# Slot placement on GpSimd in three parts, three parked batches issued by GpSimd, and the split of the maxima in two-tensor operations

## What was changed

`place` becomes three functions. `place_slots` stays where `place` was, in batch 0 at unit 2; the spare rows are computed in batch 1 at unit 10 and the experts' tile table in batch 2 at unit 10. The scatters are spread over 79 units in place of 76, and those of the spare rows start three units later. The q, k and v of batches 13 to 15 are parked by GpSimd's DMA queue behind `split(2)`, each on a semaphore of its own, and no longer by SyncE behind `write_rows(2)`. The split of the maxima keeps the positive maxima and uses a maximum of a tensor with itself in place of the scalar multiplication and the copy; the rows of ones beside k become -1.

```diff
@@ -152,6 +152,9 @@
         s_gpad = sem("s_gpad")
         s_ones = sem("s_ones")
         ROWS = 16 * 2 * SPLITS
+        LATE = 13
+        s_late_qk = [sem(f"s_late_qk{i}") for i in range(NB - LATE)]
+        s_late_v = [sem(f"s_late_v{i}") for i in range(NB - LATE)]
         CONSTANTS = 16 * 14
         s_x = [sem(f"s_x{i}") for i in range(LN_GROUPS)]
         s_dve, s_pool = sem("s_dve"), sem("s_pool")
@@ -317,6 +320,20 @@
 
             eng.wait_ge(s_rows[g % 2], ROWS * (g // 2 + 1))
 
+        def qk_parked(eng, g):
+
+            if g < LATE:
+                eng.wait_ge(s_park_qk[g % 3], 16 * (g // 3))
+            else:
+                eng.wait_ge(s_late_qk[g - LATE], 16)
+
+        def v_parked(eng, g):
+
+            if g < LATE:
+                eng.wait_ge(s_park_v[(g - 1) % 3], 16 * ((g - 1) // 3 + 1))
+            else:
+                eng.wait_ge(s_late_v[g - LATE], 16)
+
         def has_qk(b):
             return b + 3 < NB
 
@@ -337,10 +354,10 @@
         PACE = 8
 
         def scatter_unit(t):
-            return 8 + 76 * t // TILES
+            return 8 + 79 * t // TILES
 
         def spare_unit(k):
-            return 84 + k // 2
+            return 87 + k // 2
 
         def gather_unit(g):
             return UNITS * MOE1 + PACE * g + 2
@@ -467,19 +484,16 @@
             write_max(0, 0)
             read_max(0, 0)
             write_rows(2, 1, 0, first_parts[2])
-            for g in range(13, NB):
-                park_qk(g)
-                park_v(g)
 
             def body(b, i, par, moe):
                 if has_qk(b):
                     sp.wait_ge(s_part, 8 * (b + 3))
-                    sp.wait_ge(s_park_qk[(b + 3) % 3], 16 * ((b + 3) // 3))
+                    qk_parked(sp, b + 3)
                     settle(sp)
                     sp.dma_start(qk_f[:, :, :].rearrange("p s t -> p (s t)"), qk_d[b + 3]).then_inc(s_qk_in, 16)
                 if has_next(b):
                     sp.wait_ge(s_v, b + 1)
-                    sp.wait_ge(s_park_v[b % 3], 16 * (b // 3 + 1))
+                    v_parked(sp, b + 1)
                     settle(sp)
                     sp.dma_start(v_f[:, :], v_d[b + 1]).then_inc(s_v_in, 16)
                 if moe:
@@ -598,7 +612,7 @@
                         pool.tensor_tensor(w, w, picks[0], ALU.subtract).then_inc(s_gpool, 1)
                 pool.tensor_tensor(pair_b, picks[0], picks[1], ALU.add).then_inc(s_pick, 1)
 
-            def place():
+            def place_slots():
 
                 in_tile, total, tmp = wide[0], wide[1], wide[1]
                 pool.wait_ge(s_ranked, 3)
@@ -631,8 +645,10 @@
                     link(pool.tensor_tensor(tmp, picks[k], rank, ALU.mult))
                     over_experts(col[4 + k], v3(tmp))
                     link(pool.tensor_scalar(slots[:, k, :], col[4 + k], 1.0, 0.0, ALU.mult, ALU.add))
-
                 link(pool.tensor_tensor(first_spare, sums[:, 1, p:p + NE], count, ALU.subtract))
+
+            def place_spares():
+
                 link(pool.tensor_tensor(first_spare, base, first_spare, ALU.subtract))
                 j, at = spare_j[:, 0:SPARE], xT[1][:, 3 * NE:3 * NE + SPARE]
                 for e in range(NE):
@@ -640,6 +656,8 @@
                     link(pool.tensor_scalar(mark, j, first_spare[:, e:e + 1], count[:, e:e + 1], ALU.is_ge, ALU.mult))
                     link(pool.tensor_tensor(at, at if e else j, mark, ALU.add))
                 link(pool.tensor_scalar(spare[:, :], at, 1.0, 0.0, ALU.mult, ALU.add))
+
+            def place_tiles():
 
                 marks, n = wide[1], ETILES
                 for e in range(NE - 1):
@@ -737,7 +755,7 @@
 
 
             pool.memset(zeros, 0.0).then_inc(s_zset, 1)
-            pool.memset(mT[0:32, :], 1.0).then_inc(s_kones, 1)
+            pool.memset(mT[0:32, :], -1.0).then_inc(s_kones, 1)
 
             def blank(i):
                 link(pool.memset(v_s[i][:, :, :], 0.0))
@@ -755,6 +773,12 @@
             route()
             pool.wait_ge(s_ones, 2)
             split(2, first_f[2], first_parts[2])
+            for g in range(LATE, NB):
+                pool.wait_ge(s_qf, g + 1)
+                pool.wait_ge(s_kf, g + 1)
+                pool.dma_start(qk_d[g], qk_out[g % 3].rearrange("p s t -> p (s t)")).then_inc(s_late_qk[g - LATE], 16)
+                pool.wait_ge(s_v_f, g + 1)
+                pool.dma_start(v_d[g], v_outs[(g - 1) % 3]).then_inc(s_late_v[g - LATE], 16)
 
             def body(b, i, par, moe):
                 if b == 0:
@@ -784,11 +808,15 @@
                     if u == 2 and has_next(b):
                         place_v(b + 1)
                         if b == 0:
-                            place()
+                            place_slots()
                     if u == 6 and has_qk(b):
                         split(b + 3)
                     if u == UNITS // 2:
                         add_bias(b)
+                    if (b, u) == (1, 10):
+                        place_spares()
+                    if (b, u) == (2, 10):
+                        place_tiles()
                 if moe:
                     place_v(b + 1)
                     split(b + 3)
@@ -879,11 +907,11 @@
                         act.wait_ge(s_part, 8 * 3)
                     if b == 0 and u == 1:
                         rows_written(act, 1)
-                        act.wait_ge(s_park_qk[2], 16 * 4)
+                        qk_parked(act, 14)
                     if b == 0 and u == 3:
                         rows_written(act, 2)
                     if b == 0 and u == UNITS // 2:
-                        act.wait_ge(s_park_qk[0], 16 * 5)
+                        qk_parked(act, 15)
                     for half in range(2):
                         act.wait_ge(s_st, 2 * UNITS * b + 2 * u + half + 1)
                         if UNITS * b + u >= CH and half == 0:
@@ -1216,12 +1244,11 @@
 
                 part = [mparts[:, :, HEADS * i:HEADS * (i + 1)] for i in range(SPLITS)]
                 dve.wait_ge(s_mx, 4 * HEADS * (g + 1))
-                dve.tensor_scalar(part[0], mx[:, :, :], -1.0, None, ALU.mult).then_inc(s_mp, 1)
+                dve.tensor_tensor(part[0], mx[:, :, :], mx[:, :, :], ALU.max).then_inc(s_mp, 1)
                 dve.wait_ge(s_mp, 4 * g + 1)
-                dve.scalar_tensor_tensor(out=mr[:, :, :], in0=mx[:, :, :], scalar=-1.0, in1=part[0], op0=ALU.mult,
-                                         op1=ALU.subtract).then_inc(s_mp, 1)
+                dve.tensor_tensor(mr[:, :, :], mx[:, :, :], part[0], ALU.subtract).then_inc(s_mp, 1)
                 dve.wait_ge(s_mp, 4 * g + 2)
-                dve.tensor_copy(part[1], mr[:, :, :]).then_inc(s_mp, 1)
+                dve.tensor_tensor(part[1], mr[:, :, :], mr[:, :, :], ALU.max).then_inc(s_mp, 1)
                 dve.wait_ge(s_mp, 4 * g + 3)
                 dve.tensor_tensor(part[2], mr[:, :, :], part[1], ALU.subtract).then_inc(s_mp, 1)
 
@@ -1246,7 +1273,7 @@
                     dve.reciprocal(rden[:, first:c + 1, :], src[:, :, :, HD]).then_inc(s_rd, n)
                     dve.wait_ge(s_rd, CH * b + c + 1)
                     if b == 0 and first == 0:
-                        dve.wait_ge(s_park_v[2], 16 * 5)
+                        v_parked(dve, 15)
                     dve.tensor_tensor(att[:, first:c + 1, :].rearrange("p c (h e) -> p c h e", e=HD),
                                       src[:, :, :, 0:HD],
                                       rden[:, first:c + 1, :, None].to_broadcast([P, n, HEADS, HD]),
```

## What the kernel has to compute

```python
xn = (x - mean) / sqrt(var + 1e-5)
q, k, v = split((xn @ Wqkv.T + bqkv).reshape(b, n, 16, 24))
attn = softmax(q @ k.T / sqrt(8)) @ v @ Wo.T + bo
gates = softmax(xn @ gate_w + gate_b); topk_vals, topk_idx = top_k(gates, 2)
h = gelu(xn @ w1 + b1); h = gelu(h @ w2 + b2)          # for each of 8 experts
expert_out = h @ w3 + b3
out = x + attn + sum(topk_vals * expert_out[topk_idx])
```

## The kernel as it stood

| | before |
|---|---|
| median of three runs | 1144.18 us (1143.1 to 1144.48) |
| the profiled execution, its own time | 1147.02 us |
| its span in the profile | 1144.8 us |
| TensorE (PE) busy | 1083.1 us (95%) |
| VectorE (DVE) busy | 798.7 us (70%) |
| ScalarE (ACT) busy | 712.4 us (62%) |
| GpSimd (POOL) busy | 548.6 us (48%) |
| TensorE's granted clock, mean | 0.987 |

### One profiled run, no edit

One profiled execution on the slowest core, in us unless ns is written; L12 is line 12 of the kernel. 1 busy time (PEld: TensorE's weight loads), 2 busy tenths in 40 slices (PEclk: granted clock), 3 DMA queues, 4 the chain that ended last, 5 costly groups with the idle time before them and its releaser, 6 DMA issues.

```text
span 1144.8 us, 31526 instructions
## 1 busy us (share of the span) xinstructions
PE 1083.1 (95%) x12962; PEld 588.2 (51%) x12962; DVE 798.7 (70%) x1514; ACT 712.4 (62%) x943; POOL 548.6 (48%) x682
## 2 busy tenths in 40 slices
PE   3899995999999999999999999999999999999987
PEld 2533342444443444798989988644444444444432
DVE  7897893899999999322222222499999999999920
ACT  2634672677766777544444444676777777777686
POOL 2323587877878732000000000286786866865623
PEclk9999996999999999999999999999999999999999
DMA  5776516366374574888877777327547375374110
GB/s 170 245 264 199 167 26 205 105 204 197 83 236 150 148 226 120 244 237 234 227 231 237 234 223 235 114 71 218 165 126 216 90 221 175 90 206 110 44 39 19
DMA packets 134836, 193.20 MB, mean 169 GB/s; under 512 B 13718, under 2 KB 107766, under 8 KB 134646
## 3 DMA queue, kind: packets, MB, share of 16 engines
q1 hardware_dynamic: 125990, 173.35, 50.5%
q0 software_dynamic: 8704, 17.84, 5.4%
HBM read 118.69 MB, written 72.35 MB: 167 GB/s over the span
## 4 chain that ended last, share of the span: by engine, by line
PE 78%; DVE 9%; POOL 4%; DMA 3%; issue 2%; SPq 2%; ACT 2%; POOLq 0%; DVEq 0%; ACTq 0%
PE psV L966 17%; PE psS L922 16%; PE psM L922 13%; PE psS L1041 11%; PE psS L1054 6%; PE psS L1030 5%; PE psX L922 5%; DVE mx L1213 5%; DVE xn L1205 2%; PE psX L998 1%; PE psS L1022 1%; ACT probs L891 1%; SPq L398 1%; DVE stats L1186 1%; PE psX L1003 1%
## 5 line engine op out<-in xcount | busy, mean ns | idle before, releaser
L891 ACT ACTIVATE probs<-psS 128x1024 f32<-128x1024 f32 x512 | 501.3, 1022 | 198.4 <-PE psS L922 190.9
L1213 DVE TENSOR_REDUCE mx<-psM 128x1 f32<-128x512 f32 x772 | 503.9, 683 | 51.3 <-PE psM L922 42.7
L922 PE MATMUL psS<-qstack,kstack 75*32 75x512 bf16 x4096 | 317.0, 382 | 5.8 <-ACT probs L891 4.2
L922 PE MATMUL psM<-kstack,qstack 72*32 72x512 bf16 x3088 | 290.5, 384 | 6.8 <-DVE mx L1213 3.2
L689 POOL DMA_INDIRECT w_e<-slot_outs,slots x128 | 122.2, 954 | 342.5 <-ACT probs L891 312.2
L966 PE MATMUL psV<-probs,v_s 128*32 128x512 f32 x2048 | 270.0, 599 | 0.6 <-ACT probs L891 0.6
L922 PEld LDWEIGHTS psM<-kstack,qstack 72*32 72x32 bf16 x3088 | 84.6, 95 | 207.8 <-DVE mx L1213 154.5
L1213 DVE TENSOR_REDUCE mx<-psX 128x1 f32<-128x512 f32 x252 | 171.4, 680 | 5.4 <-PE psX L922 3.4
L922 PEld LDWEIGHTS psS<-qstack,kstack 75*32 75x32 bf16 x4096 | 109.9, 97 | 104.2 <-ACT probs L891 18.1
L1041 PE MATMUL psS<-h,w_e 128*128 128x256 f32 x576 | 148.0, 380 | 0.6 <-ACT h L823 0.6
L1276 DVE TENSOR_TENSOR ys<-psS,w_e 128x256 f32<-128x256 f32 x72 | 30.6, 425 | 159.5 <-PE psS L1054 159.5
(11 more groups left out here) (179 smaller groups left out, 795.1 us busy)
## 6 DMA issues: line engine op xcount, KB each, us to landing
w_e<-in_wall SPq DMA_DIRECT2D x72, 578.0 KB, 4.0
stack_rows<-parts SPq DMA_DIRECT2D x90, 384.0 KB
qstack<-stack_rows SPq DMA_DIRECT2D x64, 288.0 KB
kstack<-stack_rows SPq DMA_DIRECT2D x64, 288.0 KB
xs<-slot_rows SPq DMA_DIRECT2D x72, 128.0 KB, 3.9
slot_outs<-ys SPq DMA_DIRECT2D x72, 128.0 KB, 4.0
qk_f<-qk_rows SPq DMA_DIRECT2D x13, 512.0 KB
xn<-in_x SPq DMA_DIRECT2D x8, 512.0 KB, 5.7
```

What stands on the lines that cost most here:

```text
L891: act.activation(probs[:, u % CH, 2 * half:2 * half + 2, :], psS[:, 2 * half:2 * half + 2, :], ACT.Exp, scale=SCALE).then_inc(s_exp, 1)
L922: mm = pe.matmul(dst[32 * n:32 * (n + 1), :], lhsT[:, 32 * n:32 * (n + 1)], rhs, start=True, stop=True, tile_position=(0, 32 * n))
L1213: dve.reduce_max(mx[:, i % CH, col:col + 1], max_banks[max_bank(g, i)], AX.X).then_inc(s_mx, 1)
```

## Measured

Change in run time: -1.1%.

| | before | changed |
|---|---|---|
| median | 1144.48 us (1142.47 to 1149.44, 11 runs) | 1131.81 us (1128.72 to 1138.31, 11 runs) |
| ratio, with its 95% interval | | 0.9886 (0.9861 to 0.9912) |
| the profiled execution, span | 1144.8 us | 1133.3 us (its own time 1135.15 us) |
| TensorE, VectorE, ScalarE, GpSimd busy | 1083.1, 798.7, 712.4, 548.6 us | 1079.1, 808.6, 711.8, 552.5 us |
| TensorE's granted clock, mean | 0.987 | 0.995 |

The kernel is faster by 1.1%, some 13 us. The profiled executions are slower than the medians, by 2.5 us before (1147.02 us) and 3.3 us after (1135.15 us).

The account below looks back on a forecast made before the run. TensorE was taken to set the pace, held up once in batches 0 and 1. Idle time, low clock, parking and split summed to 21 to 26 us, taken as 22.5, giving 1121.7 us, range 1117 to 1131 us.

Parts of the forecast that it names:

- the direction: Whole kernel: faster by over 0.2% with chance 0.94, within 0.2% 0.03, slower 0.03.
- The placement's own term: Batches 0 and 1, TensorE's wait for the scatters: 12 to 13.5 us idle and 6.8 us low clock removed.
- The split of the maxima: Split of the maxima: gain of 1 to 3 us, as its cast once took 1.99 us with TensorE waiting behind it.
- The parking's term: Start of the batch, TensorE's 2.4 us wait behind the parking of batch 14: gain of 1 to 2.4 us.
- the sum: Idle time, low clock, parking and split of the maxima together: 21 to 26 us, of which 22.5 us was taken.
- The feared overtaking: Batches 4 to 6: TensorE overtakes loaded GpSimd, splits come late, idle time and low clock return, about 1149 us; slower 0.03.

## Looking back

### Why the prediction got the direction and missed the size

**The main cause of the measured time.** The slots into which GpSimd scatters the tokens' rows are now computed without the spare rows and the tile table ahead of the scatters, so the scatters of batch 0 start 15 us earlier. The kernel before held TensorE for 13.8 us until they had landed, and gave it a clock of 0.51 for the 14 us behind. Both are gone. The kernel before with the placement in three parts alone took 1132.06 us, a ratio of 0.9875 (0.9834 to 0.9916); the whole change took 1131.81 us, 0.9886 (0.9861 to 0.9912), and 0.9853 when it was run again. So the placement alone reaches the whole gain, and the other two parts add nothing on balance that can be measured. The equal times are not made of equal pieces: what the placement alone gives back stands at other places than in the changed kernel.

**The placement's own term was right.** Forecast were 12 to 13.5 us of idle time and 6.8 us of low clock, 19 to 20 us, with 0 to 2 us of the wait left. Between ScalarE's copies of the turned maxima in batches 0 and 1 the kernel before took 66.7 us and the changed one 47.7 us, a gain of 19.0 us. In the five profiles with the new placement and GpSimd's split of q and k at its usual unit this stretch gained 18.6 to 19.6 us; with that split seven units later, where TensorE waited for it in this stretch, 12.6 us. With the placement alone, VectorE kept 1.5 us of the wait.

**The split of the maxima had the wrong sign.** The prediction gave the new form, operations on two tensors, a gain of 1 to 3 us, because a cast of the old one had once taken 1.99 us with TensorE waiting behind it; why the new form should be spared this it did not say. Alone the two-tensor operations made the kernel slower, 1150.21 us and a ratio of 1.0037 (1.0011 to 1.0062), 4.2 us. In 16 batches the four operations take 25.9 us instead of 19.8 us, and TensorE waits for the last of them 10.8 us instead of 4.9 us. A subtraction of 64 elements takes 0.22 us alone and 1.21 us when it starts 0.02 us behind GpSimd's subtraction of 512 elements; it ends 0.08 us behind it. The Trainium skill, "SBUF — State Buffer", section "SBUF: two separate sides", states the rule: VectorE and GpSimd share a pair of ports as an exclusive lock for a whole instruction, and a VectorE operation takes it in a 2-port mode or, against a GpSimd operation that reads SBUF, with two SBUF inputs. The traces agree that both forms are held: in the kernel before a scalar multiplication took 1.22 us and ended 0.05 us behind an operation of GpSimd, and the new form's held operations end 0.07 to 0.10 us behind one. By that rule the new form had no way out of the lock. They do not agree with the same section's statement that whichever starts first gets the pair: the cast of 1.99 us began 0.66 us ahead of GpSimd's addition and ended 0.06 us behind it.

The subtraction that ends the split was already an operation on two tensors before and never took more than 0.34 us there. What changed for it is its start, and the first split of the maxima shows how. Up to there the kernel before and the one with the new form alone are in the same phase. In the old form the last subtraction starts together with GpSimd's next operation, at 100.91 us, and takes 0.22 us. In the new form it starts 0.02 us behind that operation, takes 1.21 us, and TensorE waits 1.59 us instead of 0.58 us. The operations ahead of it had each ended 0.02 to 0.03 us later behind GpSimd's than those of the old form. All five profiles of the new form show this wait, and none of the three of the old form. For the later splits, where the phases differ from kernel to kernel, the same cause is not shown.

In the changed kernel the cost of the form is not resolved in the time: with the old split put back it took 1131.59 us (0.9879, 0.9846 to 0.9911), although TensorE's waits fell from 13.2 to 7.0 us. The intervals leave room for some 4 us either way. The profiles show it in one stretch, the batches behind the experts, from the copy of batch 7 to that of batch 14 (324.2 us before). The four kernels with the new form and GpSimd's usual split took 2.0 to 3.3 us longer there, and those with the old form 0.7 us less and 0.8 us more.

**The parking's term did not arrive.** Forecast was a gain of 1 to 2.4 us. TensorE's wait of 2.4 us for the parking of batch 14 is indeed gone. But the kernel with placement and parking took 1131.59 us and the one with the placement alone 1132.06 us, on the same chip; their runs, 1128.81 to 1135.29 us and 1131.58 to 1133.07 us, leave room for some 2 us either way. The copy of batch 0, with which the stretch ahead of the scatters ends, stands at 151.1 to 155.8 us in the five profiles with the parking by GpSimd and at 152.0 to 154.0 us in the three without it. The term was also too large as read: with the split alone changed, the same wait was 1.25 us. In the changed kernel's trace one counterweight can be seen. VectorE reaches the count of the tiles at 137.09 us instead of 138.99 us, while GpSimd is still in the placement. The first of its three operations, on 8 elements, lasts 1.26 us instead of 0.16 us. TensorE waits 1.05 us behind it, and then has a clock of 0.63 for 4 us, in all 36 matrix products or about 2.3 us. One of the three small operations lasted over 1 us in each of the five kernels that park by GpSimd, and none did in the three that park by SyncE (0.16 to 0.17 us). That the parking changes this meeting is shown. What it costs is not: the low clock followed in two of the five profiles, and no run has the parking alone.

**Five microseconds are given back behind the placement, and this was no term of the sum.** The changed kernel was 17.2 us ahead in batch 1 and 12.1 us ahead at the end, the second profile of it 18.0 and 13.1 us. With the old split put back, nothing was given back in the one profile there is: 15.9 us ahead in batch 1 and 17.4 us at the end, after 3.7 us had been lost ahead of the copy of batch 0. So the new form of the split has a part in this loss, but it is not the only way to it: with the placement alone, and the old split, the lead fell from 19.7 to 15.4 us behind one wait of 2.5 us for stacked rows read from HBM and 10 us at half clock. In the changed kernel the pieces are waits of TensorE of 1 to 2 us behind VectorE's small operations, some of them followed by 3 to 7 us at about half clock: 2.0 us of wait and then a clock of 0.60 from 250 us on in one profile, 2 us and then 0.52 from 387 us on in the other. They stand in different places in two profiles of the same kernel, so the sum over them is chance in part. Not all are followed by the low clock: the kernel before waited 2.4 us at 118 us and kept 1.00, and the kernel with the placement alone waited 2.2 us at the same place and fell to 0.66. The Trainium skill, "TensorE: Matmul & The Clock Gate", section "Part 1: The HAM clock gate", describes the lower clock as the default that activity lifts. The traces agree in that each low stretch behind the run-up follows a wait of TensorE, the shortest of 1.05 us.

**The feared overtaking did not come.** The prediction's way to a slower kernel was that TensorE, now ahead, would have to wait for GpSimd's splits of batches 4 to 6. TensorE shows no wait for the stacked rows, the parts of q and k that these splits make, in the changed kernel; the one such wait with the placement alone came when the split had long ended. When these splits were moved seven units later in each batch, it waited 34.9 us for them and the kernel took 1192.05 us, so the mechanism is real. The slack is small: with the split of batch 3 at 164 us instead of 151 us, TensorE already waited 3.5 us.

The step that failed is the sum: 22.5 us were made of 19 to 20 us for the placement, which held, and of 2 to 5 us from parking and split. Of these the split lost 4.2 us when it was alone and the parking brought nothing that could be measured, while the 5 us given back had no place in the sum. The forecast of 1121.7 us missed by 10 us, and the measured 1131.81 us lies just above the range's end of 1131 us.

### What to carry to other kernels

When one long wait and the low clock behind it can be read in a profile, removing it is worth their sum in that stretch; then subtract something for the next waits, here 5 of 19 us, because an engine that is ahead meets others at new moments. Small terms of 1 to 3 us from side changes should not widen the sum in one direction: of two such terms here one could not be measured and the other had the wrong sign. Before a VectorE operation is rewritten to get past GpSimd, check that the new form does not need the same port: look for operations whose long cases end just behind one of GpSimd, in both forms.

### What the runs showed of the hardware

- An operation of VectorE on 8 elements in a partition lasts 0.16 us, but 1.26 us when it starts 0.05 us behind a GpSimd operation on two tensors of 512 elements, which lasts 1.28 us. The cost is that of GpSimd's operation, not its own.
- A delay of 0.02 us can decide it. An operation of VectorE that started together with one of GpSimd took 0.22 us; with a start 0.02 us behind it, it took 1.21 us.
- A VectorE operation can be held by a GpSimd operation that starts after it. With the spare rows and the tile table computed in batches 4 and 5, a subtraction that began at 291.70 us, during an indirect DMA instruction of GpSimd, lasted until 293.50 us, through GpSimd's addition from 292.14 to 293.41 us; two operations just ahead of it took 0.28 and 0.23 us during the same indirect DMA. The cast of 1.99 us in the kernel before is alike. What holds them is not settled.
- A short wait of TensorE is followed by about half clock in some executions and not in others: waits of 1.05, 2.02 and 2.21 us were, and ones of 1.60 and 2.45 us were not. The changed kernel has spans of 1125.5 to 1136.5 us in 17 executions, with mean clocks of 0.998 and 0.993 at the two ends.
